# Last row statistics of the second image pair moved ahead of the product loop, its variance and normalisation two units earlier, convolution weights sent once, uneven image pieces

## The edit

The second part of the parameters, the convolution weights, is sent to partitions 0 to 63 only. GpSimd sets `convw` to zero, and ScalarE writes the two diagonal blocks of `convw` from those partitions, where it wrote two full column halves scaled by a mask. The mask columns are gone. The four pieces of an image load have 17, 16, 14 and 9 rows in place of 14 each. The warm-up has 40 + 9 matmuls in place of 44 + 10. The statistics of chunks 5 and 6 of pair 1, with the aggregation over its chunks, are issued ahead of the loop in place of units 1 and 3. Variance, root, affine and the two halves of the normalisation come after units 5, 6, 7, 9 and 11 in place of 7, 8, 9, 11 and 13.

```diff
--- before.py
+++ after.py
@@ -87,8 +87,7 @@
 
 P_SCALE, P_G, P_B, P_GAMMA, P_BETA, P_MEAN, P_VAR, P_VT = range(8)
 P_ROW = P_VT + O
-P_MASK = P_ROW + C
-P_CONV = P_MASK + 2
+P_CONV = P_ROW + C
 P_N = P_CONV + KC * KC * C
 
 
@@ -101,10 +100,10 @@
 NEAR_WRITE, DWRITE = 16 * 2 * TURNED, (16 * 2, 16 * 4)
 ACT_SELECTS = POS // 2 - 1
 
-PIECE = H // 4
+PIECES = (0, 17, 33, 47, H)
 SIGNED = (0, 9, 17, 33, 49, H)
 SIGNS = len(SIGNED) - 1
-WARM, WARM_MORE, WARM_FIRST, WARM_LAST, WARM_END = 44, 10, 14, 3, 5
+WARM, WARM_MORE, WARM_FIRST, WARM_LAST, WARM_END = 40, 9, 14, 3, 5
 
 
 FIRST_BY_ACT = ((0, 0), (1, 0))
@@ -112,8 +111,7 @@
 FIRST_BY_POOL = ((2, 0), (3, 0), (3, 1))
 
 
-STATS_AT = {1: (5, 6), 3: (6, 7)}
-VARIANCE_AT, ROOT_AT, AFFINE_AT, NORMAL_AT = 7, 8, 9, {11: 0, 13: 1}
+VARIANCE_AT, ROOT_AT, AFFINE_AT, NORMAL_AT = 5, 6, 7, {9: 0, 11: 1}
 T_AT = {18: 0, 22: 1, 26: 2, 30: 3}
 RED_AT = {29: 0, 31: 1}
 GROUP_STEPS = (E, 4, 2)
@@ -221,6 +219,7 @@
         maxima_ready = sem("maxima_ready")
         maxima_spread = sem("maxima_spread")
         largest_ready = sem("largest_ready")
+        convw_zeroed = sem("convw_zeroed")
         convw_ready = sem("convw_ready")
         convpair_ready = sem("convpair_ready")
         taps_ready = sem("taps_ready")
@@ -404,7 +403,7 @@
             def load(p):
 
                 for k in range(4):
-                    at = slice(PIECE * W * k, PIECE * W * (k + 1))
+                    at = slice(PIECES[k] * W, PIECES[k + 1] * W)
                     sp.dma_start(xs[:, p, at], xv[p][:, at]).then_inc(x_loaded[p][k], 16)
 
             def store(p, part):
@@ -446,8 +445,8 @@
 
 
             sp.dma_start(t_span, span).then_inc(span_loaded, 16)
-            sp.dma_start(t_par[:, 0:P_MASK], params[:, 0:P_MASK]).then_inc(span_loaded, 16)
-            sp.dma_start(t_par[:, P_MASK:P_N], params[:, P_MASK:P_N]).then_inc(convw_loaded, 16)
+            sp.dma_start(t_par[:, 0:P_CONV], params[:, 0:P_CONV]).then_inc(span_loaded, 16)
+            sp.dma_start(t_par[0:C, P_CONV:P_N], params[0:C, P_CONV:P_N]).then_inc(convw_loaded, 16)
             load(0)
             sp.dma_start(eye[:], consts[:, C_P:C_N]).then_inc(eye_loaded, 16)
             load(1)
@@ -512,6 +511,7 @@
             def zeros():
 
                 pool.memset(wbias[:].rearrange("p a b c -> p (a b c)").bitcast(U32), 0).then_inc(warm_ready, 1)
+                pool.memset(convw[:].rearrange("p a b -> p (a b)").bitcast(U32), 0).then_inc(convw_zeroed, 1)
                 for p in range(PAIRS):
                     for row in (0, H + 1):
                         pool.memset(sgn[:, p, row, :], 0.0).then_inc(zeroed, 1)
@@ -599,10 +599,11 @@
 
 
                 act.wait_ge(convw_loaded, CONV_LOADS)
+                act.wait_ge(convw_zeroed, 1)
                 for b in range(2):
-                    act.activation(convw[:, :, C * b:C * (b + 1)],
-                                   t_par[:, P_CONV:P_N].rearrange("p (t c) -> p t c", t=9),
-                                   ACT.Sign, scale=t_par[:, P_MASK + b:P_MASK + b + 1]).then_inc(convw_ready, 1)
+                    act.activation(convw[C * b:C * (b + 1), :, C * b:C * (b + 1)],
+                                   t_par[0:C, P_CONV:P_N].rearrange("p (t c) -> p t c", t=9),
+                                   ACT.Sign).then_inc(convw_ready, 1)
 
             def pairs_of_weights():
 
@@ -610,7 +611,7 @@
                     for shift in range(2):
                         at = slice(C * (b ^ shift), C * (b ^ shift) + C)
                         row = P_CONV + KC * C * shift
-                        act.activation(convpair[at, b].rearrange("p t c -> p (t c)"), t_par[at, row:row + KC * C],
+                        act.activation(convpair[at, b].rearrange("p t c -> p (t c)"), t_par[0:C, row:row + KC * C],
                                        ACT.Sign).then_inc(convpair_ready, 1)
 
             def setup_roots():
@@ -1097,8 +1098,8 @@
 
 
                 dve.wait_ge(x_loaded[p][k], 16)
-                link(dve.tensor_reduce(rowsums[:, p, PIECE * k:PIECE * (k + 1)],
-                                       image(p)[:, PIECE * k:PIECE * (k + 1), :], AX.X, ALU.add))
+                link(dve.tensor_reduce(rowsums[:, p, PIECES[k]:PIECES[k + 1]],
+                                       image(p)[:, PIECES[k]:PIECES[k + 1], :], AX.X, ALU.add))
 
             def negative_mean(p):
 
@@ -1238,14 +1239,14 @@
             add_conv(1, 4, 5)
             add_conv(1, 5, 6)
             stats(1, 4, 5)
+            stats(1, 5, 6)
             add_conv(1, 6, CHUNKS)
+            stats(1, 6, CHUNKS)
 
             for p in range(PAIRS):
                 more = p + 1 < PAIRS
                 for n in range(UNITS):
                     product(p, n)
-                    if more and n in STATS_AT:
-                        stats(p + 1, *STATS_AT[n])
                     if more:
                         if n == VARIANCE_AT:
                             variance(p + 1)
@@ -1300,8 +1301,7 @@
     for i, v in enumerate(per_o):
         p[:, P_G + i] = v[of]
     p[:, P_VT:P_VT + O] = v_reduce.T[at]
-    p[:, P_ROW:P_MASK] = v_reduce[of]
-    p[np.arange(128), P_MASK + np.arange(128) // C] = 1
+    p[:, P_ROW:P_CONV] = v_reduce[of]
     p[:, P_CONV:P_N] = w.transpose(1, 2, 3, 0)[at].reshape(128, 9 * C)
 
     def turn(a, n):
```

## The program it belongs to

```python
def _L0_conv_ref(x, weight, scale):       # 3x3, 64 -> 64 channels
    y = conv(sign(x), sign(weight), padding=1)
    return y * scale[None, :, None, None]

def _L1_conv_ref(x, ...):                 # a 7x7 kernel for each pixel and each of 16 groups
    r = relu(batchnorm(w_r @ x + b_reduce))               # 64 -> 16 channels
    ker = w_s @ r + b_span                                # 16 -> 49 * 16 at each pixel
    for ki in range(7):
        for kj in range(7):
            out = out + xp[:, :, :, ki:ki + H, kj:kj + W] * ker[:, :, ki * 7 + kj][:, :, None]
    return out.reshape(B, C, H, W)

# x: (32, 64, 56, 56) float32; _gn: group norm of 32 groups, so of channel pairs
x = x + _L0_conv_ref(_gn(x), L0_conv_weight, L0_conv_scale)
x = x + _L1_conv_ref(_gn(x), ...)
```

## Where the time went without the edit

| what | value |
|---|---|
| time, median of 3 runs | 230.69 us (230.56 to 231.97) |
| the profiled execution's own time | 230.66 us |
| its span on the slowest core, core 1 | 228.9 us |
| spans of the eight cores | 226.1 to 228.9 us |
| busy: PE, VectorE (DVE), GpSimd (POOL), ScalarE (ACT) | 215.6, 182.9, 141.0, 62.2 us |
| granted TensorE clock, core 1 | 1.000 |
| chain that ended last, share of POOL folds (L588) | 47% |
| fold (L588), mean of one | 1150 ns |
| product (L1193), mean of one | 1105 ns |
| load of the convolution weights (params, second part) | 289.0 KB, 3.9 us to landing |
| load of the identity (eye) | 64.0 KB, 8.2 us to landing |
| moved in the second and third of 40 slices of the span | 272 and 305 GB/s |

### One profiled run, no edit

How to read it: one execution, slowest core, us unless ns; L and a number is a source line. 1 busy time by engine, 2 the same in 40 slices (tenths; PEclk the granted TensorE clock), 3 DMA queues, 4 the chain that set the end, 5 groups by cost and what they waited for, 6 DMA issues and landing times.

```text
span 228.9 us, 5404 instructions; the slowest of 8 cores (226.1 to 228.9 us)
## 1 busy us (share of the span) xinstructions
PE 215.6 (94%) x2258; PEld 109.6 (48%) x2258; DVE 182.9 (80%) x229; ACT 62.2 (27%) x72; POOL 141.0 (62%) x161
## 2 busy tenths in 40 slices
PE   7999999998897899999799999999999999999991
PEld 3455556653442445565444544444444445455361
DVE  2499988923799899974669989899899899999941
ACT  3254585174001942206410110101104210241210
POOL 5046051000486797772469999999999967696720
PEclk9999999999999999999999999999999999999999
DMA  5992355959995994996799999989998542253323
GB/s 107 272 305 83 67 142 130 237 162 273 346 311 196 297 301 125 245 243 268 193 214 320 288 344 292 362 284 306 215 272 248 203 118 46 93 232 83 97 104 125
DMA packets 14521, 48.90 MB, mean 214 GB/s; under 512 B 1726, under 2 KB 7279, under 8 KB 14319
## 3 DMA queue, kind: packets, MB, share of 16 engines
q1 hardware_dynamic: 8400, 40.48, 58.5%
q10 hardware_dynamic: 6096, 8.06, 13.8%
HBM read 34.87 MB, written 12.48 MB: 207 GB/s over the span
## 4 chain that ended last, share of the span: by engine, by line
POOL 47%; PE 17%; issue 12%; DVE 9%; DMA 7%; ACT 4%; ACTq 1%; POOLq 0%; SPq 0%; DVEq 0%
POOL folded L588 47%; PE obank L921 6%; PE ybank L783 5%; DVE prod L1193 5%; DMA patches<-parts_dram 4%; DMA parts_dram<-parts 3%; ACT parts L656 2%; PE ybank L882 2%; PE obank L913 1%; ACT xn L639 1%; ACT wspan L678 1%; PE ybank L966 1%; PE obank L897 1%; DVE xs L1207 1%; ACTq L662 1%
## 5 line engine op out<-in xcount | busy, mean ns | idle before, releaser
L588 POOL TENSOR_TENSOR folded<-prod 128x448 f32<-128x448 f32 x111 | 126.0, 1150 | 56.2 <-DVE prod L1193 53.7
L1193 DVE TENSOR_TENSOR prod<-ybank,relu 128x896 f32<-128x896 f32 x112 | 122.5, 1105 | 20.0 <-PE ybank L882 10.3
L882 PE MATMUL ybank<-patches,wspan 120*64 120x448 f16 x896 | 94.1, 356 | 5.9 <-DVE prod L1193 2.9
L882 PEld LDWEIGHTS ybank<-patches,wspan 120*64 120x64 f16 x896 | 46.1, 109 | 55.5 <-DVE prod L1193 24.1
L687 ACT ACTIVATE osb<-obank,alpha 128x448 f32<-128x448 f32 x13 | 8.2, 634 | 84.3 <-PE obank L913 56.7
L913 PE MATMUL obank<-folded,esum 128*32 128x448 f32 x222 | 24.1, 545 | 0.0
L897 PE MATMUL obank<-patches,wbias 120*32 120x448 f16 x448 | 23.8, 354 | 0.0
L672 ACT ACTIVATE relu<-ybank,red_bias,red_scale 64x392 f32<-64x392 f32 x16 | 12.4, 777 | 15.2 <-PE ybank L863 14.9
L921 PE MATMUL obank<-wbias 128*128 128x448 f16 x62 | 15.2, 408 | 1.3 <-POOL wbias L514 1.3
L897 PEld LDWEIGHTS obank<-patches,wbias 120*32 120x32 f16 x448 | 10.7, 96 | 11.5 <-issue 4.6
L863 PE MATMUL ybank<-xn,wred 64*32 64x196 f32 x256 | 14.9, 595 | 0.0
(11 more groups left out here) (119 smaller groups left out, 140.3 us busy)
## 6 DMA issues: line engine op xcount, KB each, us to landing
patches<-parts_dram SPq DMA_DIRECT2D x28, 960.0 KB, 12.1
xs<-x_dram SPq DMA_DIRECT2D x8, 392.0 KB, 8.5
parts_dram<-parts SPq DMA_DIRECT2D x3, 1024.0 KB, 10.2
sums_dram<-osb ACTq DMA_DIRECT2D x13, 224.0 KB, 7.0
signs<-sums_dram ACTq DMA_DIRECT2D x13, 224.0 KB, 4.8
out_dram<-xs SPq DMA_DIRECT2D x2, 896.0 KB, 4.3
parts_dram<-parts ACTq DMA_DIRECT2D x3, 512.0 KB, 5.6
blocks<-signs SPq DMA_DIRECT2D x4, 290.0 KB, 4.7
```

Source lines behind the costliest of these rows:

```text
L588: pool.tensor_tensor(folded[:, u % FOLDED, :], prod[:, u % 2, 0, :], prod[:, u % 2, 1, :], ALU.add).then_inc(fold_done, 1)
L882: mm = pe.matmul(bank("unit", p, n)[64 * t:64 * t + 64, h, 0:N], wspan[0:ROWS, stack, 2 * gp + t, h, :], of_group(e, stack, 2 * gp + t), s ...
L1193: dve.tensor_tensor(prod[:, u % 2].rearrange("m h (n c) -> m h n c", c=GC), bank("unit", p, n)[:, :, 0:N].rearrange("m h (n c) -> m h n c" ...
```

## A guess before measuring

It took the early loop to be bound by VectorE and GpSimd alternating through two product buffers, and the set-up by a chain of waits; 0.75 + 0.55 = 1.3 us, 230.69 - 1.3 = 229.4 us, range 228.3 to 230.5.

## On the chip

The changed kernel took a median of 230.17 us over 20 runs, the kernel before 231.69 us over 20 runs beside it. In some executions of either kernel the granted clock of one core falls for a stretch and the core ends some 5 us later; the ratios leave such executions out, and where few others were left the interval is wide.

A forecast was written before the change was run, and what follows sets the result against it.

The forecast's parts named there:

- 0.75 us from the loop: Early product loop: two row statistics and the aggregation move into VectorE's wait for the first patches, saving 0.75 us.
- 0.55 us from the set-up: Set-up: lighter parameter load, smaller last row sum and one warm-up matmul fewer start the convolution 0.55 us sooner.
- the earlier variance and affine factors: Product loop: variance, affine and normalisation come two units sooner; GpSimd's stalls for them stay, and nothing waited for their result.
- the chain of waits: From convolution to loop: waits carry the 0.55 us to the loop, through conversions and transfers that keep their length.
- The way to a slower kernel that was feared: Convolution: shorter warm-up leaves a gap, clock falls to 1.2 GHz, 3 us more, about 232.4 us; slower by over 1% 0.05.

The follow-up runs named there:

- the loop part by itself: The kernel before, with chunk 5 and 6 statistics of pair 1 ahead of the loop, variance and normalisation two units sooner; ratios 1.0034 and 0.9999.
- the set-up part alone: The changed kernel with statistics, variance and normalisation put back in the loop, keeping weights sent once, uneven pieces and 49 warm-up matmuls; ratios 0.9995 and 0.9983.

## Afterwards

### Why the loop came as forecast and the set-up only in part

The forecast was 229.4 us, 1.3 us under 230.69: 0.75 us from the loop and 0.55 us from the set-up. Measured was a ratio of 0.9937 (0.9914 to 0.9959), 1.45 us of 230.69, and in repetitions 0.9938 and 0.9949 (0.9891 to 1.0006).

**The main cause is the loop.** The two row statistics and the aggregation of the second pair left VectorE's stream between the products, and now run while VectorE waits for TensorE's first unit. From the first product to the eleventh it takes 14.72 us instead of 15.44 us, the same within 0.03 us on all eight cores and in every kernel with this part, and 15.44 us in every kernel without it. The forecast took 0.75 us from two idle times of GpSimd, of 0.81 and 0.29 us, where between ordinary pairs of folds it idles 0.17 us; they shrank to 0.18 and 0.18 us, and the saving is 0.72 us. That it arrives was shown by the whole change beside the same kernel with the statistics put back in the loop: 0.9949 against 0.9983 on one chip, 0.78 us, with a 95% interval of about 0.1 to 1.4 us. The times of the loop part by itself did not show it: 1.0034 (0.9993 to 1.0075) and 0.9999 (0.9934 to 1.0063), the first from six executions of which three had a core at 230.3 to 231.3 us with a granted clock of 0.993. The mean span of the eight cores does: over the executions that the ratios use it fell by 0.48 and 0.62 us with the loop part alone, and by 0.73 us from the kernel with the statistics put back to the whole change, each with a standard error of about 0.25 us. So the saving is in the cores' spans in all three comparisons; in the time of the slowest core it was seen in one of them, and the first interval still excludes the 0.997 that the saving would give.

**That the earlier variance and affine factors would be worth nothing held as far as the traces show; no run moved them alone.** GpSimd's idle times for them are 1.69 and 1.30 us before and after, only one pair of folds sooner. In the first of them the first two-operand step of the variance takes 1.12 us, where it takes 0.16 us in the set-up; on core 6 after the change it starts at 66.77 us and ends at 67.89 us, just as the pair of folds of 65.64 us ends (67.87 us). That is the rule of the Trainium skill, SBUF — State Buffer, "SBUF: two separate sides": a VectorE instruction with two SBUF inputs and a GpSimd instruction that reads SBUF exclude each other for a whole instruction. The trace agrees.

**The step that failed is that the chain of waits carries the set-up's 0.55 us to the loop on every core, through transfers that keep their length.** The start of it was nearly right: the convolution starts 0.41 us sooner in the mean of the cores (14.65 to 14.24 us), 0.47 with the set-up part alone; the row sums of the first pair were done 0.3 us sooner than before, and among kernels timed together on one chip 0.4 us sooner with the weights' load halved and 0.6 us with the whole set-up part, than without either. But the last conversion of parts ended only 0.10 us sooner in the mean (40.46 to 40.36 us), and the stretch from there to the first product, which was to keep its length, fell from 17.83 to 17.11 us. So the first product came 0.83 us sooner in the mean, but shared out unevenly: it came 1.2 to 3.0 us sooner on one core of each pair of neighbours, and on the other between 0.9 us sooner and 1.6 us later, 55.91 to 59.65 us over the chip where it was 57.57 to 59.03 us. As the slowest core sets the time, the set-up part alone gained 0.65 us in the mean span but 0.15 us on the slowest core, and in two comparisons gave ratios of 0.9995 (0.9974 to 1.0016) and 0.9983 (0.9940 to 1.0027): 0.1 to 0.4 us, neither told apart from nothing.

Two other things stand between the convolution and the loop. One was shown: VectorE takes the row sums of the second pair ahead of the first pair's adds, and where those images land late it starts the adds late, as at 21.31 us on one core and at 18.71 us on its neighbour. With two of those row sums moved behind the first add every core took 13.83 us from the convolution's start to the end of the adds, where they had taken from 12.94 to 15.41 us, and the first products lay 1.5 us apart instead of 3.7 us.

The other only fits the traces. The core of a pair of neighbours that is ahead takes less from the last conversion of parts to the first product, 16.3 to 17.0 us on the early cores and 17.4 to 17.9 us on the late ones. That fits two neighbours that share the memory's bandwidth, the first to issue having it to itself for a while, but it isn't the rule: over all eleven profiles the core that ended its conversions first took less in 32 of 44 pairs. On the four early cores TensorE didn't wait for the patches at all, so that the stretch there holds more than the transfers.

That neighbours take from each other something that other cores don't shows in the spans: over 18 executions of the changed kernel and 23 of the kernel before, when one core of a pair was longer its neighbour was shorter (mean correlation -0.55 and -0.38), and for any other two cores there was no such link (-0.02 and 0.01); in repetitions of 10 and 7 executions of the changed kernel the pairs had -0.15 and -0.53. Which shared thing it is, no run shows.

**What stays open.** Loop and set-up, 0.72 to 0.78 and 0.1 to 0.4 us, make 0.8 to 1.2 us, ratios of 0.9965 to 0.9948, where the change measured 0.9937 with an upper bound of 0.9959. Whether the set-up gives more than its own runs showed, or the first comparison came out high, the runs don't decide. With the measured parts the forecast's sum would have been 229.5 to 229.9 us, so that 229.4 us lies so near the measured 229.2 us (0.9937 of 230.69) is in part luck. The starts of the changed kernel are also less sure than one profile makes them look: in its two later profiles its convolution started at 14.66 and 14.54 us and its first product at 58.50 and 58.17 us in the mean, where the first profile has 14.24 and 57.46 us; the kernel before was profiled only once.

**The warm-up with 5 matmuls fewer cost no clock.** After the change the granted clock was 1.00 on all eight cores from 2 to 18 us, at its higher level, 2.4 GHz, and on core 6 the 63 matmuls of the convolution took 12.22 us, as against 12.23 us on core 1 before. The way to a slower kernel that was feared did not come about.

### What to carry to other kernels

Where two engines pass work through two buffers, small work of one of them between the steps costs the other's idle time, less what the slower engine's pace hides. Read the sum off the idle times of the slower engine, and put the small work into a wait that is there anyway. A saving ahead of shared transfers is not the same on all cores: compare the first step behind them on every core, earliest and latest, as a mean hides that only the slowest one counts. To see whether a small saving is there at all, though, the mean of the cores' spans is the steadier measure: here it showed the loop's saving in three comparisons where the time of the slowest core showed it in one. An engine that runs in order waits for its latest input, so look whether work that is already possible stands behind it, and what the moved work had been filling.

### What the runs showed that was not expected

- The end of the program takes one of two lengths: from the start of the last product 10.6 to 10.9 us on most cores and 11.4 to 12.6 us on others, with the change and without it, on cores that differ from profile to profile. Between core 1 before and core 6 after, both with their last add ended at 224.9 us, it is what follows that add, the last store: 3.9 and 2.5 us. This alone makes the 1.5 us between the spans of the two profiles, as much as the change measured. Two spans of single cores can therefore agree with a forecast by chance.
- Sooner on average mostly went with further apart: the spread of the first product over the cores was 1.5 us before, 2.2 and 1.7 us with the loop part alone; with the whole change it was 3.7, 2.1 and 3.8 us, with the set-up part alone 2.6 and 3.1 us. In the spans of the executions in which no core took 230 us or more, neighbours differ by 2.1 to 2.4 us in the mean with the set-up part and by 1.5 to 1.8 us in the kernel before.
- On the cores that come first, the patches no longer set the start of the loop: on four of eight cores after the change TensorE went from 14 warm-up matmuls, 2.8 us, straight to the first taps. By this trace a shorter transfer would bring nothing there.
- With the second pair's last two row sums moved behind the first pair's first add, VectorE waited 1.61 us for the convolution on a core whose images were in time, and the mean first product came at 58.27 us instead of 57.46 us: the sums had filled a wait.
